# Routing of two expert layers made in the norm tails ahead of them, the choice of four made per token group inside the experts

## The edit

The stage `route` is gone. A new class `Gates` makes logits, bias, the eight best and the exponentials inside the norm tails of `recurrence` and `delta_out`, group by group. The centring there moves from VectorE to ScalarE, and the rescaling of X from ScalarE to GpSimd, but for the last group. `experts` makes the choice of four and the normalization by `pick`, one group at a time: two groups at the start, the others at expert 11 of the group two ahead. Transposing the routes, their bias and its addition to X come two experts later than before, and for the first group inside the loop. In `delta_invert` two sets of buffers share the memory of others.

```diff
+    def keep_pool(self, pool, g):
+        pool.wait_ge(self.s_more, 2 * (self.batch(g) + 1))
+        pool.wait_ge(self.s_xn[g % 2], GT * (g // 2 + 1))
+        for i in range(GT):
+            t = g * GT + i
+            x = self.X[:, self.tile(g, i), :]
+            pool.tensor_scalar(x, x, self.more[:, 0, t:t + 1], self.more[:, 1, t:t + 1], ALU.mult,
+                               ALU.add).then_inc(self.s_keep, 1)
...
+class Gates:
...
+    def score(self, pe, g):
+        pe.wait_ge(self.tail.s_out, g + 1)
+        if g >= 2:
+            pe.wait_ge(self.s_gate, g - 1)
+        for i in range(GT):
+            t = self.tail.tile(g, i)
+            mm = pe.matmul(self.logits[:, g % 2, i * E:(i + 1) * E], self.XnT[:, t * P:(t + 1) * P], self.EX.gwT[:, :],
+                           start=True, stop=True)
+        mm.then_inc(self.s_log, 1)
+
+    def take(self, dve, g):
+        dve.wait_ge(self.s_log, g + 1)
...
+        dve.tensor_tensor(self.group(self.gates[:, :, 0:E], g), src, gb, ALU.add).then_inc(self.s_gate, 1)
+
+    def sort(self, dve, g):
+        dve.wait_ge(self.s_gate, g + 1)
+        for i in range(GT):
+            t = self.tail.tile(g, i)
+            dve.max(self.best[:, t, :], self.gates[:, t, 0:E]).then_inc(self.s_best, 1)
+
+    def compare(self, dve):
+        dve.wait_ge(self.s_best, NT)
+        dve.tensor_tensor(self.diff[:, :, :], self.gates[:, :, 0:E], self.best[:, :, 0:1].to_broadcast([P, NT, E]),
+                          ALU.subtract).then_inc(self.s_diff, 1)
+        dve.wait_ge(self.s_diff, 1)
+        dve.memset(self.best[:, :, TOPK:8], FAR).then_inc(self.s_four, 1)
+
+    def raise_all(self, act):
+        act.wait_ge(self.s_diff, 1)
+        act.activation(self.weight[:, :, :], self.diff[:, :, :], ACT.Exp).then_inc(self.s_exp, 1)
...
 def recurrence   # TensorE, in the loop over c
                 if c >= 2:
                     tail.turn(pe, c - 2)
+                if c >= 4:
+                    if c == 4:
+                        pe.wait_ge(s_few, 2)
+                    gates.score(pe, c - 4)
             for g in range(NG - 2, NG):
                 tail.turn(pe, g)
+                gates.score(pe, g - 2)
+            for g in range(NG - 2, NG):
+                gates.score(pe, g)
...
                 tail.root(act, g)
+                if g >= 1:
+                    tail.centre_act(act, g - 1, g)
                 if g >= 2:
                     tail.out(act, g - 2)
-                    tail.keep(act, g - 2)
...
-                    tail.centre(dve, g - 1)
                     tail.prepare(dve, g - 1)
...
+                if g >= 5:
+                    gates.take(dve, g - 5)
+                if g >= 6:
+                    gates.sort(dve, g - 6)
...
-def route(nc, name, XnT, C, EX, routes):
...
 def experts
-        TURN_AT, BIAS_AT, START_AT = 2, 5, 8
-        STATS_AT = 5
+        TURN_AT, BIAS_AT, START_AT = 4, 7, 10
+        STATS_AT, PICK_AT = 5, 11
...
+            def pick(g):
+                t, u = slice(g * GT, (g + 1) * GT), g % 2
+                for i in range(GT):
+                    dve.match_replace(others[:, u, i, :], gates.best[:, g * GT + i, :], gates.gates[:, g * GT + i, :],
+                                      FAR).then_inc(s_left, 1)
+                dve.wait_ge(s_left, GT * (g + 1))
+                dve.scalar_tensor_tensor(taken[:, u, :, :], others[:, u, :, 0:E], FAR, gates.weight[:, t, :], ALU.is_equal,
+                                         ALU.mult).then_inc(s_pick, 1)
+                dve.wait_ge(s_pick, 3 * g + 1)
+                dve.reduce_sum(total[:, u, :], taken[:, u, :, :], AX_X).then_inc(s_pick, 1)
+                dve.wait_ge(s_pick, 3 * g + 2)
+                dve.reciprocal(inv[:, u, :], total[:, u, :]).then_inc(s_pick, 1)
+                dve.wait_ge(s_pick, 3 * g + 3)
+                dve.tensor_tensor(routes[:, t, :], taken[:, u, :, :], spread(inv[:, u, :], E), ALU.mult).then_inc(s_route, 1)
...
             limit(0)
             limit(1)
-            start(0)
+            pick(0)
             for n in range(N):
                 g, e = divmod(n, E)
                 if n + 2 < N:
                     limit(n + 2)
+                if e == 0:
+                    dve.wait_ge(s_route, g + 1)
                 weigh(n)
+                if n == 2:
+                    start(0)
+                if n == 3:
+                    pick(1)
+                if e == PICK_AT and g + 2 < NG:
+                    pick(g + 2)
                 if e == START_AT and g + 1 < NG:
                     start(g + 1)
...
 def delta_invert
-        kb, kT, kbT, lad, gt, step = map(lanes, ("kb", "kT", "kbT", "lad", "gt", "step"))
-        bgk = kT
+        kb, kT, kbT, lad, gt = map(lanes, ("kb", "kT", "kbT", "lad", "gt"))
+        bgk, step = kT, kbT
...
 def delta_out   # TensorE
-            for g in range(NG + 4):
-                if g >= 4:
+            for g in range(NG + 5):
+                if 4 <= g < NG + 4:
                     tail.turn(pe, g - 4)
+                if g >= 5:
+                    gates.score(pe, g - 5)
```

More of the change, by code:

```diff
@@ L212, in out, with __init__, sb, begin @@
             act.mul(dst, src, self.gcol[:, 1:2]).then_inc(self.s_out, 1)
+class Gates:
+    def __init__(self, nc, ctx):
+        def sb(n, shape):
+            return ctx.enter_context(nc.sbuf_tensor(f"gates_{n}", shape, F32))
+        self.gates = sb("gates", [P, NT, E + 8])
+        self.best = sb("best", [P, NT, 8])
+        self.weight = sb("weight", [P, NT, E])
+    def begin(self, st, tail, XnT, EX, logits):
+        self.tail, self.XnT, self.EX, self.logits = tail, XnT, EX, logits
+        self.diff = st.sb("g_diff", [P, NT, E])
+        self.s_far = st.sem("g_far")
+        self.s_log = st.sem("g_log")
+        self.s_gate = st.sem("g_gate")
+        self.s_best = st.sem("g_best")
+        self.s_diff = st.sem("g_diff")
+        self.s_exp = st.sem("g_exp")
+        self.s_four = st.sem("g_four")
+    def group(self, t, g):
+        if self.tail.across:
+            return t.rearrange("p (b c) e -> p b c e", b=B)[:, :, g, :]
+        return t[:, g * GT:(g + 1) * GT, :]
+    def pad(self, pool):
+        pool.memset(self.gates[:, :, E:E + 8], FAR).then_inc(self.s_far, 1)
+    def score(self, pe, g):
[9 more added lines that the diff above has]
+        dve.wait_ge(self.s_log, g + 1)
+        gb = self.EX.gb[:, :].rearrange("p (o e) -> p o e", o=1).to_broadcast([P, GT, E])
+        src = self.logits[:, g % 2, 0:GT * E].rearrange("p (t e) -> p t e", e=E)
+        dve.tensor_tensor(self.group(self.gates[:, :, 0:E], g), src, gb, ALU.add).then_inc(self.s_gate, 1)
[13 more added lines that the diff above has]
+        act.activation(self.weight[:, :, :], self.diff[:, :, :], ACT.Exp).then_inc(self.s_exp, 1)
@@ L1446, in __init__, with recurrence @@
         self.gb = sb("gb", [P, E])
-def recurrence(nc, name, X, XnT, C, W, gain, M, EX):
+def recurrence(nc, name, X, XnT, C, W, gain, M, EX, gates):
     with Stage(nc, name) as st:
@@ L1469, in recurrence @@
         tail = NormTail(st, X, XnT, C, 1, gain=gain, across=True)
+        gates.begin(st, tail, XnT, EX, bu[:, :].rearrange("p (u n) -> p u n", u=2))
         s_w = st.sem("w")
@@ L1506, in _ @@
             tail.set_gain(pool)
+            gates.pad(pool)
+            for g in range(NG - 1):
+                tail.keep_pool(pool, g)
         @block.tensor
@@ L1552, in _ @@
                 turn_expert(c)
-                if c == TB - 1:
+                if c == 1:
                     pe.wait_ge(s_e, 64)
@@ L1582, in _ @@
                 tail.root(act, g)
+                if g >= 1:
+                    tail.centre_act(act, g - 1, g)
                 if g >= 2:
                     tail.out(act, g - 2)
-                    tail.keep(act, g - 2)
-            for g in range(NG - 2, NG):
-                tail.out(act, g)
-                tail.keep(act, g)
+            tail.out(act, NG - 2)
+            tail.centre_act(act, NG - 1, NG)
+            tail.out(act, NG - 1)
+            tail.keep(act, NG - 1)
+            gates.raise_all(act)
         @block.vector
@@ L1611, in _ @@
                     tail.invert(dve, g - 1)
-                    tail.centre(dve, g - 1)
                     tail.prepare(dve, g - 1)
+                if g == 2:
+                    dve.wait_ge(s_small, 1)
+                    dve.tensor_copy(EX.b1[:, :], p_w[:, 0:E]).then_inc(s_few, 1)
+                    dve.tensor_copy(EX.gwT[:, :], p_w[:, E:2 * E]).then_inc(s_few, 1)
+                if g >= 5:
+                    gates.take(dve, g - 5)
+                if g >= 6:
+                    gates.sort(dve, g - 6)
@@ L1614, in _ @@
             tail.invert(dve, NG - 1)
-            tail.centre(dve, NG - 1)
             tail.prepare(dve, NG - 1)
-            dve.wait_ge(s_small, 1)
-            dve.tensor_copy(EX.b1[:, :], p_w[:, 0:E]).then_inc(s_few, 1)
-            dve.tensor_copy(EX.gwT[:, :], p_w[:, E:2 * E]).then_inc(s_few, 1)
```

(65 more changed lines are left out.)

## The program it belongs to

```python
t = x * jax.lax.rsqrt(jnp.mean(x * x, axis=-1, keepdims=True) + EPS) * scale
g = jnp.einsum('bth,eh->bte', t, gate_w) + gate_b
vals, idx = jax.lax.top_k(g, K)
w = jax.nn.softmax(vals, axis=-1)
route = jnp.sum(jax.nn.one_hot(idx, E, dtype=t.dtype) * w[..., None], axis=-2)
...
def step(acc, p):
    w1, b1, w2, b2, r = p
    h = jnp.einsum('bth,ih->bti', t, w1) + b1
    s = _swiglu(h)
    y = jnp.einsum('bti,hi->bth', s, w2) + b2
    return (acc + r[..., None] * y, None)
...
x = x + _L1_attn_a_ref(...)   # the recurrence ("scan")
x = x + _L1_ffn_ref(...)
x = x + _L1_attn_b_ref(...)   # the delta rule
x = x + _L1_ffn_ref(...)
```

## Baseline

| | before |
|---|---|
| median of 3 runs (lowest to highest) | 2116.15 us (2110.64 to 2117.76) |
| the profiled execution | 2110.06 us |
| its span | 2108.2 us |
| PE busy in it | 1887.1 us (90%) |
| DVE | 1434.9 us (68%) |
| ACT | 1044.2 us (50%) |
| POOL | 490.7 us (23%) |

### Profiler output for the unedited kernel

The page is one execution under the profiler, slowest core; times in us unless marked ns, Lnnn a source line. Parts: engine busy times, 40 slices in busy tenths (PEclk is TensorE's granted clock), DMA queues, the critical chain, the costliest instruction groups (busy, mean ns, idle before and its releaser), DMA issues. The chain is left out here.

```text
span 2108.2 us, 43018 instructions
## 1 busy us (share of the span) xinstructions
PE 1887.1 (90%) x15254; PEld 1171.8 (56%) x15254; DVE 1434.9 (68%) x3231; ACT 1044.2 (50%) x1456; POOL 490.7 (23%) x439
## 2 busy tenths in 40 slices
PE   5799999989579999999998975999977999579999
PEld 3454545466224444444445544777755989557776
DVE  5477777664377888888845456788856554667787
ACT  2488888743404655655675334333445431523333
POOL 1100000002300000000000020566646215036666
PEclk9899999999858999999999996999988999779999
DMA  4300000000232242233300010000000000000000
GB/s 118 85 23 18 20 22 15 10 1 1 79 54 45 44 57 47 42 56 48 52 17 2 1 43 1 1 1 1 1 12 1 1 1 2 1 1 11 11 11 11
DMA packets 47417, 51.10 MB, mean 24 GB/s; under 512 B 12284, under 2 KB 30860, under 8 KB 47252
## 3 DMA queue, kind: packets, MB, share of 16 engines
q1 hardware_dynamic: 44336, 47.31, 11.5%
q10 hardware_dynamic: 2964, 2.28, 0.4%
HBM read 37.63 MB, written 11.93 MB: 24 GB/s over the span
## 5 line engine op out<-in xcount | busy, mean ns | idle before, releaser
L1329 ACT ACTIVATE attn2s_Pr<-attn2s_scores 128x1024 f32<-128x1024 f32 x288 | 282.4, 1022 | 177.7 <-PE attn2s_scores L1217 120.2
L1896 POOL TENSOR_TENSOR X<-X,moe_part 128x512 f32<-128x512 f32 x252 | 320.0, 1270 | 213.8 <-DVE moe_part L1848 213.5
L1371 DVE TENSOR_REDUCE attn2s_top<-attn2s_rows 128x1 f32<-128x512 f32 (+3 forms) x640 | 298.3, 525 | 54.4 <-PE attn2s_rows L1236 52.9
L1761 PEld LDWEIGHTS moe_y<-experts_w2T,moe_glu 128*128 128x128 f32 x2048 | 268.0, 192 | 120.7 <-issue 117.6
L749 ACT ACTIVATE attn0s_Pr<-attn0s_scores 128x1024 f32<-128x1024 f32 x288 | 277.6, 1024 | 42.3 <-PE attn0s_scores L682 36.8
L1816 ACT ACTIVATE moe_glu<-moe_limited 128x512 f32<-128x512 f32 x256 | 160.9, 629 | 263.5 <-DVE moe_limited L1839 263.5
L1752 PE MATMUL moe_h<-XnT,experts_w1T 128*128 128x512 f32 x512 | 267.0, 604 | 22.5 <-PEq L54 22.5
L1761 PE MATMUL moe_y<-experts_w2T,moe_glu 128*128 128x128 f32 x2048 | 269.2, 275 | 0.0
L1839 DVE TENSOR_SCALAR moe_limited<-moe_h,experts_b 128x512 f32<-128x512 f32 x256 | 192.1, 750 | 65.2 <-PE moe_h L1752 64.3
L682 PE MATMUL attn0s_scores<-attn_Q,attn_K 32*128 32x128 f32 (+3 forms) x2304 | 193.9, 410 | 12.3 <-ACTq L738 9.9
L1848 DVE TENSOR_TENSOR moe_part<-moe_y,routes 128x512 f32<-128x512 f32 x256 | 176.9, 691 | 33.4 <-PE moe_y L1761 0.8
(11 more groups left out here) (360 smaller groups left out, 2620.6 us busy)
## 6 DMA issues: line engine op xcount, KB each, us to landing
attn2s_Qm<-attn_qc SPq DMA_DIRECT2D x144, 64.0 KB
attn2s_Q<-attn_qc SPq DMA_DIRECT2D x144, 64.0 KB
attn_Q<-attn_q SPq DMA_DIRECT2D x64, 48.0 KB
attn_qc<-attn2p_parts SPq DMA_DIRECT2D x8, 384.0 KB
attn2s_Km<-attn_kc SPq DMA_DIRECT2D x144, 16.0 KB
attn2s_K<-attn_kc SPq DMA_DIRECT2D x144, 16.0 KB
X<-in_L_attn_a_x_dram SPq DMA_DIRECT2D x8, 256.0 KB, 4.3
attn_q<-attn0p_outq SPq DMA_DIRECT2D x8, 256.0 KB
```

Of the source, the lines that this page charges most:

```text
L1329: act.activation(Pr[:, (NB * u + i) % NPR, 2 * h:2 * h + 2, :], scores[:, h, :, :], ACT.Exp, scale=scale).then_inc(s_exp, 1)
L1371: ins = dve.reduce_max(top[:, j, qb, kb // 4 + 1:kb // 4 + 2], rows[:, c % NR, at:end], AX_X)
L1761: mm = pe.matmul(y[:, n % RING, i, :], glu[:, n % RING, i * P:(i + 1) * P], EX.w2T[:, e, :], start=True, stop=True)
L1896: pool.tensor_tensor(xt, xt, part[:, n % RING, :, :], ALU.add).then_inc(s_sum, 1)
```

## Measured

The edit saved 1.3% of the run time.

| | before | after |
|---|---|---|
| median (lowest to highest) | 2115.12 us (2110.64 to 2117.76, 4 runs) | 2089.00 us (2087.13 to 2089.97, 4 runs) |
| ratio, 95% interval | | 0.9872 (0.9859 to 0.9885) |
| profiled execution | 2110.06 us | 2087.13 us |
| its span | 2108.2 us | 2085.3 us |
| PE busy | 1887.1 us | 1889.4 us |

What follows compares the result with a forecast made beforehand. The prediction put the routing gaps before both expert stages on the critical path, since every engine waits for them. Sum: 2116.15 - 42 (routing) + 3 (norm tails) = 2077 us, range 2067 to 2090 us.

Steps and rivals of the forecast that it cites:

- The routing stage: Ahead of both expert stages: removing the stage and its barrier leaves about 6 us, saving about 21 us each, 42 us together.
- one group of scores: Behind the last copy into XnT: four of the 32 tiles are still scored there, 1.7 us.
- a table load: Behind the last copy into XnT: perhaps 1.3 us, counted within the estimate of 6 us.
- The norm tails: Tails of the scan and the delta rule: 0 to 3 us longer each, 3 us together.
- the mechanism: Norm tails: TensorE waits for the copy before scoring, and the next group's transposes stand behind that; 0 to 3 us each.
- centring on ScalarE costs the same as rescaling there did: Norm tails: ScalarE gives its keep, 1.63 us per group, to GpSimd and takes the centring at about the same price.
- The choice inside the experts: Both expert stages: choosing four takes some 1.4 us per group on VectorE and should fit, 0 to 2 us a stage.
- an earlier start: Expert stages: an earlier first expert gives back about the 0 to 2 us that the choices cost a stage.
- 11 us of choices with 37 us of idle VectorE: Expert stages: all eight choices of a stage take some 11 us, VectorE has 37 us idle, so they should fit.

## Looking back

### Why the prediction was right, and where 15 us of it went

The forecast was 2077 us, in a range of 2067 to 2090; the kernel took 2089.0 us, 12 us more and close to the upper end. Direction and main cause were right; two smaller terms were too small.

**The routing stage, forecast at 42 us for both places: right, in part by luck.** The main cause of the outcome is that the stage between norm and experts is gone: from the last copy into XnT to the first expert product it took 27.5 and 27.4 us and now takes 7.4 and 5.6 us, 41.9 us less in the two profiled executions. That this meets the forecast so closely is luck in part. The prediction left one group of scores, 1.7 us, behind the last copy, and added 1.3 us for a table load. In the trace 4.2 us of scores came after that copy at the scan, where three groups were left, and 2.5 us at the delta rule, where two were; the table load, 1.28 us, ran beside them and cost nothing. With the centring and rescaling moved as in the change but the routing stage left in place the kernel took 2121.05 us against 2117.35 us, so nothing of the gain comes from unloading VectorE.

**The norm tails, forecast at 3 us together: wrong in size, 9.8 us.** The prediction named the mechanism, that the next group's transposes stand behind the scores, but put it at 0 to 3 us a tail. In the delta rule's tail (+6.0 us) it lengthened a ring: ScalarE's centring, TensorE's transposes of the norm, the scores, the next products' transposes, ScalarE's copy of these, and the next centring. Groups came to take 5.89 us, and ScalarE idled 3.08 us in each. With the scores issued behind those transposes and the products, and nothing else changed, groups took 3.42 us, the tail fell from 40.0 to 33.0 us and the kernel to 2081.11 us. The other part of the mechanism as predicted, that TensorE waits for ScalarE's copy before it scores, was 0.15 us at most in the groups read; it is the scores' own time in the ring that counts. And the clock more than doubled the price: TensorE's granted clock was 0.51 in that stretch (1.2 GHz nearly throughout) and 1.00 (2.4 GHz) in the one trace of the other order. In another run, with the same order in this tail but a group at 2.4 GHz, that group took 4.44 us. So of the 2.47 us a group 1.0 us is the order and 1.45 us the lower clock. In the scan's tail (+3.8 us) another step failed: that centring on ScalarE costs the same as rescaling there did. The duration is the same, about 1.65 us, but the rescaling came behind the copy into XnT and held nobody up, while the centring comes ahead of it. The one bank for transposes is then free later, and the next products stand behind those transposes. With centring and rescaling moved alone, and no scores, this tail grew by 2.8 us, to 38.0; with the scores pulled ahead of its transposes in the changed kernel it lost 1.1 of its 39.0 us and took 37.9. Together that is about the 3.8 us.

**The choice inside the experts, forecast to fit for 0 to 2 us per stage, given back by an earlier start: wrong, 5.0 and 3.2 us.** The prediction compared sums, 11 us of choices with 37 us of idle VectorE. What counted was how much comes at one point: the bias is added to X at expert 10, the whole choice follows at expert 11, and the masking in it took 0.78 us and not 0.22. Each of the six choices in the loop delayed TensorE by 0.45 us, a period of 30.20 us for 29.75, some 2.7 us a stage. With the choice cut in two parts three experts apart the period was 29.75 us again; whether it is the cut or the distance from the bias that does it was not separated. The earlier start did not pay it back: from the first product to the bias of the second group, less the 3.5 us by which that bias was moved back, the first stage took 2.2 us longer and the second 0.5 us. In both, TensorE waited 1.4 us for the second group's choice. How much these starts show beyond that wait is open: with centring and rescaling moved alone, where the experts are those of before, the same stretch of the second stage took 3.8 us longer.

The pieces: -41.9 + 9.8 + 8.2 = -23.9 us, against a forecast of -42 + 3 = -39. The measured medians differ by 26.1 us.

### What to carry to other kernels

A stage that does little work but stands alone between two barriers costs its whole length; moving its work into neighbours pays even if they grow. But give each moved piece its place by what stands behind it in that engine's order: work whose result is not needed soon must not stand in front of what another engine waits for. And in a loop that runs close to its limit, compare what is added at one point with the lead at that point, not with the idle time of the whole loop.

### What was not expected of the hardware

VectorE's masking and its scaling read two inputs from the on-chip memory, and each was held while GpSimd added. In the timeline of the kernel after:

```profile
1896.65 1.26 POOL L1947 TENSOR_TENSOR X<-X,moe_part 128x512 f32<-128x512 f32 x1 [0.58 <-DVE moe_part L1876]
...
1897.22 0.78 DVE L1884 SCALAR_TENSOR_TENSOR moe_taken<-moe_others,gates_weight 128x64 f32<-128x64 f32 x1
...
1898.64 0.74 DVE L1867 TENSOR_SCALAR moe_limited<-moe_h,experts_b 128x512 f32<-128x512 f32 x1
...
1899.44 1.12 PE L1776 MATMUL moe_h<-XnT,experts_w1T 128*128 128x512 f32 x2 [0.19 <-DVE moe_limited L1867]
```

The masking began while GpSimd's addition ran (1896.65 to 1897.91) and ended at 1898.00, just behind it; alone it takes 0.22 us. The clipping behind it came late, and TensorE waited for it. The clipping itself, which reads the matmul result and one column, keeps its 0.75 us beside GpSimd's additions. The Trainium skill, page "GPSIMD Engine Reference", section "1. Specifications", says that GpSimd shares its interfaces to the on-chip memory with VectorE and contends with VectorE instructions that have two inputs there; the trace agrees, 780 ns for 224. In the run with the choice cut in two the hold followed the position: the masking now began just ahead of one of GpSimd's additions and took 0.22 us in the median, and the scaling, which now began inside that addition, took 0.80 us. No run here took GpSimd's addition away, so the cause of the hold is argued from these starts and ends and not shown by an experiment.

TensorE's granted clock over 12 us of the delta rule's tail was 1.00 (2.4 GHz) in the kernel before and 0.51 (nearly all at 1.2 GHz) in the kernel after. It fell at about 1805. From 1796 to 1803 TensorE had been busy 2.54 of 7 us and from 1803 to 1805 2.00 of 2 us, all at 1.00; from 1805 to 1806 it was busy throughout at 0.52. Its wait for ScalarE's centring, 0.91 us ahead of the transposes at 1807.16, came only after the fall. Over the whole tail the clock was 0.71, 0.77 and 0.71 in the three traces with the scores in front of the transposes, and 0.85, 0.86 and 0.87 in the three without. But the same instructions that had 0.51 over those 12 us kept 0.86 in another run, so what decides was not settled.
